# Attention and mixture-of-experts kernel: score products over all 128 rows with zeros beside each head's k, tile products spread between score waves, and q and k stored once

## The chip, the cores and the metric

The kernel runs on one core of a Trainium2 chip. The metric is the device time of one execution in microseconds (us): the median of three runs is 722.52 us, from 722.35 to 724.78. A change within 0.5% of that (3.6 us) is about what the measurement can't tell from no change.

## The reference

The input is four sequences of 512 tokens, 256 wide. An attention layer with 16 heads of 16 channels is followed by a layer of 32 experts, of which each token takes 8; both are wrapped in layer norms and added to the input:

```python
x = x + _layernorm(_L0_attn_ref(_layernorm(x), Wqkv, Wo))
x = x + _layernorm(_L0_ffn_ref(_layernorm(x), wg, w1, v1, w2))
# attention: rotary q and k, causal softmax
scores = jnp.einsum('bhqd,bhkd->bhqk', q, k) / math.sqrt(D)
attn = jax.nn.softmax(jnp.where(causal, scores, -jnp.inf), axis=-1)
op = jnp.einsum('bhqk,bhkd->bhqd', attn, v)
# experts: top 8 of softmax(x @ wg.T), weights divided by their sum
h = jax.nn.silu(x @ w1[e]) * (x @ v1[e]);  out += weight * (h @ w2[e])
```

## The kernel before

There are 16 tiles of 128 tokens, and 16 groups G of four heads (four groups to a sequence). The instructions of each engine are written out by hand: every engine walks through the same numbered slots H, from -56 on, and tables at the head of the file say in which slot a step of a tile, a score wave or an expert step stands. Each engine works in order, and semaphores tie them together, so a slot has no fixed length.

**Tiles (`project`).** For tile t: layer norm on DVE with its power on POOL, two transposes on PE, the product for q and k (512 columns, L879), the product for v (256 columns, L879), the rotary multiplications on DVE (L696, L698) and their sum on POOL (L417), four transposes back (L909, called the turn). ACT then makes a rounded high part `qkTh` and DVE the rest `qkTl`; each is 16 rows to a head. The precision of a 32-bit product comes from three terms that stand below each other in 48 rows: high by high, high by low, low by high. The copies are written to `qk_dram`: q as (high, low, high), k as (high, high, low), so six stores of 128 KB to a tile, three on ACT's queue and three on SP's (`spill_high`, `spill_rest`).

**Groups.** `load_stacks(G)` on SP waits until all of a sequence's stores have landed and brings a group's 48 rows to a head into `qs` and `ks`: the even heads of a pair in rows 0 to 47, the odd ones in rows 64 to 111. Rows 48, 49 and 112, 113 are two more terms: the row maxima of the scores beside q, ones beside k.

**Waves.** The triangle of a group's scores is cut into five waves. `scores(n)` (L944) puts one wave into two PSUM banks, one for each head parity, and DVE takes the row maxima (`maxima`, L721, L725); there is one such pair of banks after the first waves, so `scores(n)` waits for the maxima of wave n-1. When a group's five waves are through, its maxima are cut in two parts, turned on PE (L951), copied and put by SP into `qs`. `weigh(n)` (L971) makes the transposed scores less the maxima, ACT takes the exponential (L536), and `weigh_values` (L986) multiplies by v. `scores` runs LEAD = 9 waves ahead of `weigh`. Both add a causal mask by a bf16 product (L919) in the early waves. A wave has 1024 moving columns: two products of 512, four of 256, or two of 384 and two of 128, always one for either parity:

```python
WAVES = [[(0, 3, 0)], [(0, 2, 0), (0, 0, 384)], [(0, 1, 0), (1, 1, 256)], [(1, 3, 0)], [(1, 2, 0), (1, 0, 384)]]
rows, L = slice(64 * par, 64 * par + TERMS), P * (r + 1)
last = nc.tensor.matmul(S[:, par, col:col + L], qs[rows, k, h, r * P:(r + 1) * P], ks[rows, k, h, 0:L], ...)
```

**After that.** `close(T)` makes the output projection, both norms and the router of a tile. From slot 72 on, 96 expert steps, one to two slots, have six gate products and six up products of 512 columns (L1047) and twelve down products of 256 (L1079); the waves of slots 72 to 158 stand between them.

Seven tiles are projected before slot 0; the other nine follow one to five slots, from slot 0 to 45. Ten slots hold five waves, one group and two tiles, and repeat.

## Time and profile before

| | us |
|---|---|
| median of three runs | 722.52 |
| the profiled execution | 724.26 |
| its span, first to last instruction | 722.5 |
| PE busy | 670.5 (93%) |
| DVE busy | 502.5 (70%) |
| POOL busy | 457.6 (63%) |
| ACT busy | 324.6 (45%) |
| granted TensorE clock, mean | 0.96 |

PE is TensorE's products, PEld its weight loads, SP the engine that issues most transfers. A busy share is a mean over stages that differ, so the stages are read one by one; a granted clock of 1.00 is 2.4 GHz and 0.50 is 1.2 GHz. The span has four stages: up to the first `weigh` at 52.88 us; the waves beside nine tiles, up to slot 40 at 134.17; the waves beside the first four closes, up to slot 72 at 198.09; and the expert steps.

### The profile page before, as it was taken

The numbers are of one execution on the slowest core, as the hardware profiler recorded it, in microseconds if no ns is written. First come the engines' busy times: TensorE is split into PE (matmuls) and PEld (weight loads), VectorE is DVE, ScalarE is ACT, GpSimd is POOL, SyncE is SP. The second block draws the span as 40 slices with busy tenths as digits, with TensorE's granted clock in tenths as the row PEclk, the third lists the DMA queues.
The fourth block names the chain that finished last, engine by engine and source line by source line (L and its number), as shares of the span: only waits on it lengthen the run. The fifth ranks groups of instructions, "written<-read, shape, count | busy, mean of one in ns | idle before, by whom it ended". The sixth has DMA issues, their size and how long they took to land.

```text
span 722.5 us, 11639 instructions
## 1 busy us (share of the span) xinstructions
PE 670.5 (93%) x3988; PEld 490.1 (68%) x3988; DVE 502.5 (70%) x870; ACT 324.6 (45%) x544; POOL 457.6 (63%) x399
## 2 busy tenths in 40 slices
PE   6868888989799999999999999999999999999995
PEld 3524455445366777777776777788788878788885
DVE  4775666547577876778787875667865576867775
ACT  2313344435354545554564555544534444544432
POOL 2311111145156678687587979668989988898872
PEclk9968999969799999999999999999999999999999
DMA  3885555552245526252723324344443445454530
GB/s 120 223 231 132 152 137 145 141 147 46 49 136 136 154 77 179 83 154 78 190 90 123 111 75 147 113 122 165 145 127 125 140 137 169 133 188 149 163 98 29
DMA packets 78158, 94.98 MB, mean 131 GB/s; under 512 B 8692, under 2 KB 51188, under 8 KB 78100
## 3 DMA queue, kind: packets, MB, share of 16 engines
q1 hardware_dynamic: 64576, 86.96, 42.0%
q10 hardware_dynamic: 13524, 7.28, 3.5%
q8 instruction: 32, 0.52, 0.3%
q14 instruction: 26, 0.21, 0.1%
HBM read 78.94 MB, written 14.94 MB: 130 GB/s over the span
## 4 chain that ended last, share of the span: by engine, by line
PE 71%; DVE 9%; POOL 8%; issue 6%; ACT 2%; DMA 2%; SPq 1%; ACTq 0%; DVEq 0%; POOLq 0%
PE GU L1047 31%; PE AC L1079 15%; PE AC L879 6%; PE OB L986 5%; PE SW L971 4%; POOL qkTl L463 3%; DVE negmax L725 2%; PE SW L944 2%; PE SIDE L879 2%; POOL w13l L454 2%; PE GU L944 1%; PE SIDE L873 1%; PE SIDE L909 1%; DMA ks<-qk_dram 1%; PE GU L919 1%
## 5 line engine op out<-in xcount | busy, mean ns | idle before, releaser
L463 POOL TENSOR_TENSOR qkTl<-rope_cos,qkTh 128x512 fp32r<-128x512 f32 x96 | 131.1, 1365 | 75.6 <-ACT qkTh L597 75.4
L1047 PE MATMUL GU<-xh,w13h 128*128 128x512 f32 x384 | 159.7, 416 | 4.0 <-DVE rope_cos L796 2.8
L1047 PE MATMUL GU<-xl,w13h 128*128 128x512 f32 x384 | 151.6, 395 | 0.0
L1047 PE MATMUL GU<-xh,w13l 128*128 128x512 f32 x384 | 151.4, 394 | 0.0
L454 POOL TENSOR_TENSOR w13l<-w13f,w13h 128x768 fp32r<-128x768 f32 x64 | 127.1, 1986 | 18.5 <-ACT w13h L582 18.5
L536 ACT ACTIVATE probs<-SW 128x1024 f32<-128x1024 f32 x80 | 82.1, 1026 | 116.5 <-PE SW L971 114.4
L800 DVE TENSOR_TENSOR rope_cos<-rope_cos,wqkv_sb 128x512 f32<-128x512 f32 x96 | 122.6, 1277 | 3.3
L591 ACT ACTIVATE rope_cos<-GU 128x512 f32<-128x512 f32 x96 | 57.4, 598 | 146.9 <-PE GU L1047 138.7
L796 DVE SCALAR_TENSOR_TENSOR rope_cos<-rope_cos,GU 128x512 f32<-128x512 f32 x96 | 65.4, 682 | 49.2 <-ACT rope_cos L591 49.2
L1047 PEld LDWEIGHTS GU<-xh,w13h 128*128 128x128 f32 x384 | 72.4, 189 | 23.6 <-DVE rope_cos L796 4.8
L1047 PEld LDWEIGHTS GU<-xh,w13l 128*128 128x128 f32 x384 | 72.2, 188 | 17.1
L1047 PEld LDWEIGHTS GU<-xl,w13h 128*128 128x128 f32 x384 | 72.5, 189 | 10.8
L805 DVE TENSOR_TENSOR rope_cos<-rope_cos,GU 128x512 f32<-128x512 f32 x96 | 65.9, 686 | 19.2 <-PE GU L1047 13.2
L417 POOL TENSOR_TENSOR rope_cos<-rope_cos,sin_xnT 128x512 f32<-128x512 f32 x16 | 20.7, 1295 | 77.2 <-DVE sin_xnT L698 77.2
L1079 PE MATMUL AC<-w2h,qkTh 128*128 128x256 f32 x384 | 65.9, 293 | 0.3 <-ACT qkTh L597 0.3
L597 ACT CAST qkTh<-rope_cos 128x512 fp32r<-128x512 f32 x96 | 58.8, 613 | 12.6 <-DVE rope_cos L805 12.4
L457 POOL TENSOR_TENSOR w2l<-w2f,w2h 128x768 fp32r<-128x768 f32 x32 | 63.5, 1985 | 1.2 <-ACT w2h L584 1.2
L1079 PEld LDWEIGHTS AC<-w2h,qkTh 128*128 128x128 f32 x384 | 55.6, 189 | 10.3 <-issue 3.4
L1079 PE MATMUL AC<-w2h,qkTl 128*128 128x256 f32 x384 | 61.7, 283 | 0.2 <-POOL qkTl L463 0.2
L1079 PE MATMUL AC<-w2l,qkTh 128*128 128x256 f32 x384 | 61.4, 282 | 0.0
L879 PE MATMUL AC<-wqkv_sb,sin_xnT 128*128 128x512 f32 (+1 forms) x128 | 56.2, 570 | 3.3 <-ACT sin_xnT L513 2.3
L582 ACT CAST w13h<-w13f 128x768 fp32r<-128x768 f32 x64 | 53.5, 836 | 1.9 <-issue 1.9
(122 smaller groups left out, 974.8 us busy)
## 6 DMA issues: line engine op xcount, KB each, us to landing
w13f<-w SPq DMA_DIRECT2D x64, 384.0 KB, 3.3
w2f<-w SPq DMA_DIRECT2D x32, 384.0 KB, 3.5
wqkv_sb<-gT_dram SPq DMA_DIRECT2D x64, 192.0 KB, 3.3
wqkv_sb<-gT_dram SPq DMA_DIRECT2D x64, 128.0 KB, 3.5
qk_dram<-qkTh ACTq DMA_DIRECT2D x48, 128.0 KB, 2.8
qs<-qk_dram SPq DMA_DIRECT2D x30, 192.0 KB, 3.7
ks<-qk_dram SPq DMA_DIRECT2D x30, 192.0 KB, 4.6
qk_dram<-qkTl SPq DMA_DIRECT2D x32, 128.0 KB, 3.2
```

What stands on the lines that cost most here:

```text
L454: nc.gpsimd.tensor_tensor(w13l[:, r % 2, c], w13f[:, c], f32(w13h[:, r % 2, c]), ALU.subtract).then_inc(w_split[c], 1)
L457: nc.gpsimd.tensor_tensor(w2l[:, r % 2], w2f[:], f32(w2h[:, r % 2]), ALU.subtract).then_inc(w_split[c], 1)
L463: nc.gpsimd.tensor_tensor(hidl[:, s % 2], hid[:, s % 2], f32(hidh[:, s % 2]), ALU.subtract).then_inc(hidl_ready, 1)
L536: nc.scalar.activation(probs[:, n % RING], SW[:], ACTF.Exp).then_inc(exp_done, 1)
L591: nc.scalar.activation(hid[:, s % 2], GU[:, 0], ACTF.Tanh, scale=0.5).then_inc(tanh_ready, 1)
L597: nc.scalar.copy(hidh[:, s % 2], hid[:, s % 2]).then_inc(hidh_ready, 1)
L796: nc.vector.scalar_tensor_tensor(hid[:, s % 2], hid[:, s % 2], 1.0, GU[:, 0], ALU.add, ALU.mult).then_inc(silu_ready, 1)
L800: nc.vector.tensor_tensor(hid[:, s % 2], hid[:, s % 2], gateB[:, s % GRING], ALU.mult).then_inc(gated, 1)
L805: nc.vector.tensor_tensor(hid[:, s % 2], hid[:, s % 2], GU[:, 1], ALU.mult).then_inc(hid_ready, 1)
L879: last = nc.tensor.matmul(dst, a[:, c], w[:, c], start=(c == 0), stop=(c == KC - 1))
L1047: last = nc.tensor.matmul(GU[:, part], w[:, r % 2, kc, (2 * j + part) * P:(2 * j + part + 1) * P], xx[:, kc, t0:t0 + SEQ], start=(kc == 0 ...
L1079: last = nc.tensor.matmul(AC[:, k // 2, (k % 2) * EMB:(k % 2 + 1) * EMB], hh[:, s % 2, k * P:(k + 1) * P], w[:, r % 2, j, :], start=(s % P ...
```

## The change

**Products over all rows.** `ks` has one more dimension for the parity. The even head's k lies in rows 0 to 49 of its copy and the odd head's in rows 64 to 113 of the other, with zeros in all other rows, so `scores` and `weigh` multiply over 128 rows, and the other head's q meets zeros. The zeros are set once by memsets on POOL and DVE at the start and on POOL between the tiles; before a slot of `qs` is filled again, SP copies zeros over the four rows of old maxima (`clear_maxima`).

**Stores and loads.** `qk_dram` keeps two copies, not three; a load takes 32 rows and 16 rows in two transfers. A group has eight load transfers and two clearing ones where it had four. For groups 0 and 1 ACT issues the odd heads' half. The load of x for tiles 8 to 11 stands five slots later.

**Order.** LEAD is 8; the first eight waves keep their slots. In the slots from 0 on, the v product stands one slot later and the turn one earlier; the turn of tile 6 stands in slot -7. DVE has the rotary step ahead of the maxima. The first maxima are turned in slot -8, ahead of wave 5. The first four closes start at slot 45 instead of 46. PE starts with three products of zeros.

```diff
-LEAD = 9
+LEAD = 8
-TURN_QK = [7 if t < BEFORE_W and t != 3 else 5 for t in range(TILES)]
-TURN_MAX = [10 * G - 5 if G else -7 for G in range(GROUPS)]
-CLOSE_AT = [46 + 4 * i for i in range(4)] + [start + 5 * i for start in (88, 126, 178) for i in range(4)]
+TURN_QK = [7] * 3 + [5] + [7] * (BEFORE_W - 5) + [15] + [4] * (TILES - BEFORE_W)
+TURN_V = [2] * BEFORE_W + [3] * (TILES - BEFORE_W)
+SCORES_AT = [2 * n - 17 if n < LEAD else 2 * (n - LEAD) + 1 for n in range(NWAVE * GROUPS)]
+TURN_MAX = [10 * G - 5 if G else -8 for G in range(GROUPS)]
+CLOSE_AT = [45 + 4 * i for i in range(4)] + [start + 5 * i for start in (88, 126, 178) for i in range(4)]
-X_AT = {-22: 2, 5: 3}
+X_AT = {-17: 2, 5: 3}
...
-        ks = sb("ks", [P, SLOTS_STACK, 2, SEQ], F32R)
+        ks = sb("ks", [P, SLOTS_STACK, 2, 2, SEQ], F32R)
...
+                engine.dma_start(f32(stack[row:row + 2 * HD, k]), both[par, :, 2 * g:2 * g + 2]).then_inc(s_load[k], 16)
+                engine.dma_start(f32(stack[row + 2 * HD:row + TERMS, k]), high[par, :, 2 * g:2 * g + 2]).then_inc(s_load[k], 16)
...
+            nc.vector.memset(probs[:, 0, 0], 0.0).then_inc(s_zero, 1)
+            nc.vector.memset(f32(qs[:, 1]), 0.0).then_inc(s_blank[1], 1)
+            for h in range(2):
+                nc.vector.memset(f32(ks[:, 1, h]), 0.0).then_inc(s_blank[1], 1)
...
+            for i in range(3):
+                nc.tensor.matmul(GU[:, 0], probs[:, 0, 0, 0:P], probs[:, 0, 0], start=True, stop=True)
...
-                        rows, L = slice(64 * par, 64 * par + TERMS), P * (r + 1)
-                        last = nc.tensor.matmul(S[:, par, col:col + L], qs[rows, k, h, r * P:(r + 1) * P],
-                                                ks[rows, k, h, 0:L], start=(n >= EARLY and e == 0), stop=True, skip_group_check=True)
+                        L = P * (r + 1)
+                        last = nc.tensor.matmul(S[:, par, col:col + L], qs[:, k, h, r * P:(r + 1) * P],
+                                                ks[:, k, h, par, 0:L], start=(n >= EARLY and e == 0), stop=True, skip_group_check=True)
```

On PE, from slot 10 on, before: the turn (L909) and the product for q and k stand ahead of one wave's scores, and the product for v (L879, 256 columns) ahead of the next.

```order
L909 MATMUL SIDE<-ident_f,rope_cos 128x128 x4
L879 MATMUL AC<-wqkv_sb,sin_xnT 128x512 x2
L919 MATMUL GU<-mask_b,ident_b 128x256 x2
L944 MATMUL GU<-ks,qs 128x384 x2
L944 MATMUL GU<-ks,qs 128x128 x2
L919 MATMUL SW<-ident_b,mask_b 128x2x128 x2
L971 MATMUL SW<-qs,ks 128x384 x2
L971 MATMUL SW<-qs,ks 128x128 x2
L994 MATMUL OB<-ident_f,oT 128x128 x4
L879 MATMUL AC<-wqkv_sb,sin_xnT 128x256 x2
L873 MATMUL SIDE<-ident_f,xn 128x128 x2
```

The same place now (L949 is the old L879, L1013 the scores, L1039 `weigh`, L1062 the old L994).

```order
L949 MATMUL AC<-wqkv_sb,sin_xnT 128x512 x2
L989 MATMUL GU<-mask_b,ident_b 128x128 x2
L1013 MATMUL GU<-ks,qs 128x512 x2
L989 MATMUL SW<-ident_b,mask_b 128x2x128 x2
L1039 MATMUL SW<-qs,ks 128x384 x2
L1039 MATMUL SW<-qs,ks 128x128 x2
L1062 MATMUL OB<-ident_f,oT 128x128 x4
L943 MATMUL SIDE<-ident_f,xn 128x128 x2
L989 MATMUL GU<-mask_b,ident_b 128x256 x2
L1013 MATMUL GU<-ks,qs 128x384 x2
L1013 MATMUL GU<-ks,qs 128x128 x2
L949 MATMUL AC<-wqkv_sb,sin_xnT 128x256 x2
```

The v product has moved behind the next wave's scores, and the turn of the tile before has gone from here to the slot ahead of it.

On DVE over the same waves, before: a wave's maxima and the two cuts (L733, L735) stand ahead of the rotary step (L696, L698).

```order
L725 TENSOR_REDUCE negmax<-GU 128x2 x2
L733 CAST maxhl<-negmax 128x2x8
L735 TENSOR_TENSOR maxhl<-negmax,maxhl 128x2x8
L696 TENSOR_TENSOR rope_cos<-AC,rope_sb 128x512
L698 TENSOR_TENSOR sin_xnT<-AC,rope_sb 128x256 x2
L659 BN_STATS ln_stat<-xt 128x6
L662 BN_AGGR ln_mv<-ln_stat 128x2
L664 TENSOR_SCALAR ln_var<-ln_mv 128x1
L725 TENSOR_REDUCE negmax<-GU 128x2
```

Now (L749, L751 rotary; L778, L782 maxima; L790, L792 cuts):

```order
L749 TENSOR_TENSOR rope_cos<-AC,rope_sb 128x512
L751 TENSOR_TENSOR sin_xnT<-AC,rope_sb 128x256 x2
L782 TENSOR_REDUCE negmax<-GU 128x2
L711 BN_STATS ln_stat<-xt 128x6
L714 BN_AGGR ln_mv<-ln_stat 128x2
L716 TENSOR_SCALAR ln_var<-ln_mv 128x1
L782 TENSOR_REDUCE negmax<-GU 128x2 x2
L790 CAST maxhl<-negmax 128x2x8
L792 TENSOR_TENSOR maxhl<-negmax,maxhl 128x2x8
```

The rotary step has moved ahead of the maxima of the wave that is scored right behind the product for q and k.

SP's queue around the loads of group 1, before (L308, L313 stores; L295 x; L328 loads):

```order
L308 DMA qk_dram<-qkTh 128x2x128
L313 DMA qk_dram<-qkTl 128x2x128 x2
L295 DMA xt<-x 128x4x256
L328 DMA qs<-qk_dram 48x2x512 x2
L328 DMA ks<-qk_dram 48x2x512 x2
```

And now (L331 stores; L300, L301 loads; L317 x):

```order
L331 DMA qk_dram<-qkTl 128x2x128 [waits qkTl_ready]
L331 DMA qk_dram<-qkTl 128x2x128
L300 DMA qs<-qk_dram 32x2x512 [waits s_spill_low1,s_blank1,s_spill_high1,s_spill_high0,s_spill_low0]
L301 DMA qs<-qk_dram 16x2x512
L300 DMA ks<-qk_dram 32x2x512
L301 DMA ks<-qk_dram 16x2x512
```

One store and the load of x are gone from ahead of it; the odd heads' four transfers stand on ACT's queue.

## Rows read from the trace of the kernel before

**Rows 1.** Windows by stage: stretch, length, busy by engine, granted clock, DMA share, GB/s.
```profile
0.00:52.88 52.88, 37.18 (x151) 20.99 (x151) 34.95 (x81) 11.76 (x25) 13.87 (x19) 0.88 0.67 191
52.88:134.17 81.29, 72.38 (x430) 39.68 (x430) 51.20 (x105) 32.56 (x50) 14.36 (x16) 0.89 0.56 139
113.81:134.17 20.36, 18.43 (x120) 10.05 (x119) 12.39 (x25) 8.44 (x13) 3.04 (x3) 0.92 0.53 137
134.17:198.09 63.92, 54.92 (x374) 29.32 (x372) 38.17 (x89) 27.37 (x47) 21.72 (x24) 0.81 0.38 94
198.09:467.53 269.44, 265.45 (x1657) 193.95 (x1658) 202.31 (x350) 141.81 (x229) 199.93 (x199) 1.00 0.43 122
```

**Rows 2.** PE's timeline among the expert steps: start, length, line, tiles, shapes, count.
```profile
210.08 0.39 PE L1047 MATMUL GU<-xh,w13l 128*128 128x512 f32 x1
210.40 0.50 PE L944 MATMUL SW<-ks,qs 48*128 48x256 f32 x4
210.83 0.74 PE L1079 MATMUL AC<-w2h,qkTh 128*128 128x256 f32 x4
211.41 0.64 PE L1079 MATMUL AC<-w2l,qkTh 128*128 128x256 f32 x4
211.89 0.64 PE L1079 MATMUL AC<-w2h,qkTl 128*128 128x256 f32 x4
...
219.33 0.50 PE L971 MATMUL SW<-qs,ks 50*128 50x512 f32 x2
219.76 0.50 PE L1047 MATMUL GU<-xh,w13h 128*128 128x512 f32 x1
220.10 0.39 PE L1047 MATMUL GU<-xl,w13h 128*128 128x512 f32 x1
220.33 0.39 PE L1047 MATMUL GU<-xh,w13l 128*128 128x512 f32 x1
```

**Rows 3.** PE's timeline in a stretch at half clock.
```profile
184.11 0.79 PE L944 MATMUL GU<-ks,qs 48*128 48x384 f32 x4
184.83 0.39 PE L951 MATMUL OB<-ident_f,maxhl 128*32 128x128 f32 x1
```

**Rows 4.** Chain of waits: four products of 128 columns.
```profile
16.20 0.45 PE SW L909 x4
```

**Rows 5.** PE's waits from 113.81 to 134.17: who, total, times, longest.
```profile
PE GU L919 <- DVE negmax L725: 1.4, 1, 1.4
```

**Rows 6.** PE's timeline: the product for q and k, twice.
```profile
117.01 1.88 PE L879 MATMUL AC<-wqkv_sb,sin_xnT 128*128 128x512 f32 x4
...
126.23 3.29 PE L879 MATMUL AC<-wqkv_sb,sin_xnT 128*128 128x512 f32 x4
```

**Rows 7.** DVE's timeline: the rotary step, and what follows it.
```profile
121.23 0.69 DVE L696 TENSOR_TENSOR rope_cos<-AC,rope_sb 128x512 f32<-128x512 f32 x1
...
122.50 0.42 DVE L659 BATCH_NORM_STATS2 ln_stat<-xt 128x6 f32<-128x256 f32 x1
```

**Rows 8.** DVE's timeline before 52.88; in brackets the idle time before and its releaser.
```profile
1.02 0.48 DVE L654 MEMSET OB<- 128x512 f32 x1
...
4.37 0.43 DVE L659 BATCH_NORM_STATS2 ln_stat<-xt 128x6 f32<-128x256 f32 x1 [2.35 <-DMA xt<-x]
...
41.22 0.69 DVE L704 TENSOR_TENSOR qkTl<-SW,qkTh 128x512 fp32r<-128x512 f32 x1 [1.70 <-DMA qk_dram<-qkTl]
...
44.48 1.29 DVE L725 TENSOR_REDUCE negmax<-GU 128x2 f32<-128x768 f32 x2 [0.30 <-PE GU L944]
```

**Rows 9.** SP's timeline: the issue of group 1's q loads.
```profile
39.16 1.19 SPq L328 DMA_DIRECT2D qs<-qk_dram  x2
```

**Rows 10.** PE's timeline: wave 5, the turned maxima, the first weigh.
```profile
47.20 0.39 PE L919 MATMUL AC<-mask_b,ident_b 128*128 128x128 bf16 x2 [2.77 <-DMA ks<-qk_dram]
...
48.25 0.39 PE L951 MATMUL OB<-ident_f,maxhl 128*32 128x128 f32 x1
...
52.87 0.79 PE L971 MATMUL SW<-qs,ks 50*128 50x512 f32 x2
```

More of the change, by code:

```diff
@@ L279, in place, with wait_stacks, load_half @@
             return s // PARTS, s // PER, s % PER // PARTS, s % PARTS
+        def wait_stacks(engine, G):
+            for r in range(2):
+                engine.wait_ge(s_spill_high[r], 32 * QT // 2 * (G // PERB + 1))
+                engine.wait_ge(s_spill_low[r], 32 * QT // 2 * (G // PERB + 1))
+            wait(engine, weigh_psum, NWAVE * (G - SLOTS_STACK + 1))
+            if G < SLOTS_STACK:
+                engine.wait_ge(s_blank[G], 3)
+            alone(engine)
+        def load_half(engine, G, par):
+            b, g, k = G // PERB, G % PERB, G % SLOTS_STACK
+            for which in range(2):
+                both = qk_dram[b, which].rearrange("(a r d) m t -> r (d m) a t", r=2, d=HD)
+                high = qk_dram[b, which, :, which].rearrange("(a r d) t -> r d a t", r=2, d=HD)
+                row = 64 * par
+                stack = ks[:, :, :, par] if which else qs
+                engine.dma_start(f32(stack[row:row + 2 * HD, k]), both[par, :, 2 * g:2 * g + 2]).then_inc(s_load[k], 16)
+                engine.dma_start(f32(stack[row + 2 * HD:row + TERMS, k]), high[par, :, 2 * g:2 * g + 2]).then_inc(s_load[k], 16)
         @block.sync
@@ new lines, in clear_maxima @@
+            def clear_maxima(G):
+                if G >= SLOTS_STACK:
+                    for par in range(2):
+                        row, other = 64 * par + TERMS, 64 * (1 - par)
+                        sp.dma_start(f32(qs[row:row + 2, G % SLOTS_STACK]), f32(ks[other:other + 2, G % SLOTS_STACK, :, par])
+                                     ).then_inc(s_load[G % SLOTS_STACK], 16)
+            def load_stacks(G):
+                wait_stacks(sp, G)
+                clear_maxima(G)
+                for par in ((0,) if G < 2 else (0, 1)):
+                    load_half(sp, G, par)
@@ L406, in _, with blank @@
         def _(pool):
+            def blank(k, part):
+                if part == 0:
+                    nc.gpsimd.memset(f32(qs[:, k]), 0.0).then_inc(s_blank[k], 1)
+                else:
+                    nc.gpsimd.memset(f32(ks[:, k, part - 1]), 0.0).then_inc(s_blank[k], 1)
+            for part in range(3):
+                blank(0, part)
             pool.wait_ge(s_prep, 1)
@@ L491, in _ @@
                     project(t, step)
+                    if step == 2 and t < 6:
+                        blank(2 + t // 3, t % 3)
                 for T, step in at_slot(H, CLOSE_AT):
@@ L642, in _ @@
                     close(T, step)
+                for G, step in at_slot(H, LOAD_AT[:2]):
+                    if step == 0:
+                        wait_stacks(act, G)
+                        load_half(act, G, 1)
                 if H in GATES_AT:
@@ L1094, in _ @@
                         transpose_output(n // NWAVE - 1)
[L1095 to L1099 removed]
+                if H in SCORES_AT:
+                    scores(SCORES_AT.index(H))
+                if H in TURN_MAX:
+                    transpose_maxima(TURN_MAX.index(H))
                 for s, step in at_slot(H, STEP_AT):
[L1101 removed]
+                    if step == (0 if s else -1) and s < STEPS:
                         gate_product(s)
```

151 lines of the change are left out of this document (76 added, 75 removed).

## The prediction

> **What bounds the kernel now.** I read the page's 40 slices first, for the places where PE is not full or its clock not whole, then the windows by stage, PE's timeline within a stage, its waits, and the chain of waits up to the first `weigh`. In the windows [rows 1] the reader is to compare the length of a stretch with PE's busy time and the granted clock. From 198.09 to 467.53, where expert steps and waves share PE, PE is busy 265.45 of 269.44 us at a clock of 1.00: whatever shortens PE's work there shortens the kernel. From 52.88 to 134.17 (four periods of ten slots) PE is idle 8.9 of 81.29 us and the clock is 0.89, so about 22% of that time, 18 us, runs at 1.2 GHz. From 134.17 to 198.09 PE is idle 9.0 of 63.92 us at 0.81, so some 24 us run at half clock. In these two stages neither engine is full; what ends last is a loop in which `scores` waits for the maxima of the wave before and DVE waits for those scores. Up to 52.88 PE is idle 15.7 us and the chain runs through the stores of q and k and the loads of the groups. From 467.53 on there are no waves and the diff changes nothing.
>
> **Products over 128 rows: -8.8 us.** What does a wave cost PE today? Between expert products, one of 512 columns starts 0.23 us after the other (220.10 to 220.33), and four of 256 take 0.48 (211.41 to 211.89) [rows 2]. The four score products of 256 start 0.32 after the gate product before them, so 0.09 is lost on the way in; 0.43 passes until the down products start, and the first four of these take 0.58 instead of 0.48, so 0.10 is lost on the way out. For two of 512 (219.33) it is 0.43, and 0.34 instead of 0.23 behind them. Either way a visit costs 0.62 to 0.63 us. It is 1024 columns, which at 2.4 GHz would be 0.43 one after the other, so this row doesn't tell whether the two heads, in rows 0 to 63 and 64 to 127, run side by side. The stretch at half clock does [rows 3]: the same 1024 columns pass in 0.72 us, and one after the other they would need 0.85. So they do run side by side today, the visit streams only 512 columns' time, and it loses the rest on entering, on loading weights with nothing before them to hide it, and on leaving.
>
> Over 128 rows the heads go one after the other, but like the products around them. A wave of two 512 then costs 2 x 0.23 = 0.46, of four 256 0.48. Of two 384 and two 128, the former lie between 0.12 and 0.23 each, 0.175 by columns, and the latter at 0.11 (four in 0.45 [rows 4]): 0.58. Two of five waves save 0.17 us, one 0.14, two 0.04: 0.11 on average. From slot 72 there are 44 `weigh` and 35 `scores` visits: 79 x 0.11 = 8.8 us, all on PE's path. Bounds: -13 if the 128-column products also keep the pace by columns (0.46 to 0.48 for each wave), -4 if other engines take half. The early visits have a bf16 mask product of full height ahead of them and save little; I put 0.4 us into each period below.
>
> The Trainium skill, TensorEngine Tiling (Array Packing), speaks for both sides. Under Theoretical Speedup it promises up to twice the speed for contractions of at most 64 rows, which this change gives up; under Key Properties it says that a change of tiling mode drains the engine, which this change takes away. By the first alone the change would add 0.21 us to a visit (a rival below), by the second it would remove the 0.20 lost at the ends; the rows show both, and the ends together with the uncovered load weigh more.
>
> **Tile products between the scores: -11 us.** One period is 20.36 us long with PE idle 1.93 [rows 1]. Of this, 1.4 is one wait for the maxima [rows 5]: the rotary step, 1.27 us from 121.23 to 122.50 [rows 7], and a norm stand ahead of these maxima while PE has nothing but a wave to do. The period also has a stretch at half clock: the same product for q and k takes 3.29 us in it and 1.88 outside [rows 6], which costs 1.4. Without both the period would be 17.0, and 16.6 with the wave saving. The new order puts the v product, the turn or the other tile's product between any two waves' scores. One new wait arises: behind the product for q and k of an even tile, DVE does the rotary step (1.27) and then the maxima (up to 1.29 [rows 8]), and PE has only `weigh`, four transposes of the output and two of x until the next scores, about 2.0 us; I estimate 0.6 us of idle time from that. So 17.2 a period, 3.1 us less, 12.6 in four. The first period begins at half clock behind an idle PE, which I take to stay (1.4): -11. Bounds: -17 if all idle time (8.9) and half of the 18 us at half clock go, 0 if the clock falls as before and the waits only move. That the clock rises with the idle time gone is my choice: in this trace the half-clock stretches follow the waits.
>
> **First closes: -5 us.** From 134.17 to 198.09 the loss is 9.0 idle and up to 12 from the clock. Here the norms of the closes, not the tiles, are mixed with the maxima; the change moves closes by one slot, lets y go ahead of the maxima, and takes a third of ACT's stores away. A quarter of the 21 is my estimate, since the chain of a close itself (product, norm, product, norm, router) stays. Bounds: -15 and +2.
>
> **Up to the first `weigh`: -4.5 us.** Wave 5 waits 2.77 us for group 1's keys, until 47.20, and the first maxima are turned only behind it, at 48.25; `weigh` follows at 52.87 [rows 10]. The loads of group 1 are issued from 39.16 [rows 9]. The turn now stands ahead of wave 5, so it waits for the first five maxima alone. These end at 45.77 now, and before them DVE idles 1.70 us on a store of tile 4 and spends 0.69 on tile 6's low part [rows 8], whose turn goes to slot -7. That gives 45.77 - 2.39 = 43.4, the cuts and the turn at about 43.9 instead of 48.25, and 4.4 us earlier for `weigh`; the third fewer stores make it 4.5. Against it: ACT now stands in its queue until the stores of the first sequence have landed, then issues four loads, and behind it wait the copies of tiles 4 to 6, hence PE's products for tile 6. PE waited 15.7 us in this stage, so I cost it at nothing; if it decides, the gain is gone. For group 1, ACT's half of the loads stands behind tile 5's stores. At the start DVE has a memset of 512 and three of 1024 more; 512 took 0.48 [rows 8], so about 3.4 us, of which 2.35 lie in the wait for x [rows 8]: the first norm comes 1.0 us later. The three products of zeros may return that by a higher clock in the first product; the two together at zero. Bounds: -8 and +1.
>
> **At no cost.** A group has ten transfers to issue instead of four, at some 0.6 us each [rows 9], two tiles two fewer: 16 in a period of 17 us instead of 12 in 20, and loads stand 16 slots ahead of their scores. It costs once SP's queue fills a period. With LEAD 8 the turn of the maxima still stands five slots ahead of `weigh`, about 8.5 us, and the way from turn to `weigh` took 4.6 [rows 10].
>
> **The sum.** The profiled execution took 724.26 us (span 722.5). 724.26 - 8.8 - 11 - 5 - 4.5 = 695.0. It ran 1.7 above the median of 722.52, so the forecast for the median is 693 us.
>
> **Rivals.**
> - *The loop stays the bound.* The waits move and the clock falls as before: the tile stage and the closes give nothing. For it: DVE is on the loop and gets no less work. Against: it is busy only 51.2 of 81.29 us [rows 1]. Then -8.8 and -4.5: 709 us.
> - *All waits and half-clock stretches go.* -8, -17, -15 and -9, or -49: 674 us. Against it: the close chain stays.
> - *Another engine takes over among the expert steps.* POOL is busy 199.93 and DVE 202.31 of 269.44 us there; if their order rather than their load decides, the 8.8 are lost: 702 us. Against it: PE idles 4.0 us in all of that stage.
> - *The second head's columns are paid in full.* If the ends and the uncovered load don't belong to the 64-row form and stay, each visit gains 0.21 us of streaming. With 160 visits that is +34 us, less the 20.5 of the other stages: 736 us. From 0.13 us a visit on, the kernel is slower than before. Against it: the products around a visit show neither loss.
>
> **How the numbers follow.** Forecast 0.55 (its own range 684 to 703), loop 0.20, all waits gone 0.12, another engine 0.08, second head 0.05. The range 681 to 709 holds the forecast, the engine case and nearly all of the loop case, and leaves out some 0.18. 0.5%, 3.6 us, is about what can't be told from no change. Faster by more: all but the last and a little of the loop case, 0.92; same 0.03; slower 0.05.
>
> **What would show it.** A visit among the expert steps in 0.46 to 0.58 us with 0.23 on either side; the stage between the weigh of slot 72 and that of slot 158 shorter by 8 to 9 us; a period of ten slots near 17 us, a clock near 1.00 in it, and no wait over 1 us for maxima; the first `weigh` near 48 us. The forecast is wrong if the half-clock stretches come back in each period, if PE waits for DVE or POOL between expert products, or if PE stands for the copies of tile 6 until after 48 us.

## The result and the profile after

The changed kernel takes 713.99 us (median of 4 runs, 708.98 to 715.88), the one before 723.65 us on the same chip (4 runs, 722.35 to 725.50). The ratio is 0.9857, with a 95% interval from 0.9829 to 0.9885. It is faster, but by a third of the 29.5 us that were forecast (722.52 to 693), and 714 lies outside the range of 681 to 709. The profiled execution took 715.88 us, its span 714.1. The four runs differ with the granted clock: 0.980, 0.981, 0.987 and 0.992 go with 715.88, 715.65, 712.33 and 708.98 us, so the stages below are those of the longest of the four, 1.9 us above the median.

The windows by stage, cut at the same places as in [rows 1] (the `weigh` of slots 0, 40, 72 and 158; the third row is the last full period before slot 40). Columns: stretch, length, busy time of PE, PEld, DVE, ACT, POOL, granted clock, DMA share, GB/s.

```profile
0.00:50.88 50.88, 39.64 (x152) 23.70 (x152) 36.12 (x80) 11.50 (x25) 21.87 (x28) 0.93 0.54 150
50.88:120.22 69.34, 65.13 (x435) 44.04 (x434) 50.79 (x108) 32.36 (x51) 14.56 (x16) 1.00 0.59 146
102.58:120.22 17.64, 16.97 (x120) 11.31 (x119) 12.13 (x25) 8.25 (x13) 3.10 (x4) 1.00 0.51 130
120.22:182.93 62.71, 52.68 (x374) 37.48 (x372) 37.14 (x87) 28.49 (x48) 21.77 (x24) 0.89 0.34 89
182.93:459.11 276.18, 262.69 (x1655) 215.71 (x1656) 204.50 (x353) 141.81 (x229) 197.65 (x199) 0.99 0.41 119
```

Read against [rows 1], the preamble is 2.0 us shorter (forecast 4.5), the tile stage 11.95 (forecast 11), the closes 1.2 (forecast 5), and the expert stage is 6.7 us **longer** (forecast 8.8 shorter). What lies behind slot 158 is unchanged (254.97 before, 254.99 after). So the stage to look at is the expert stage, and there two columns: PE is busy 2.8 us less, but idle 13.5 us where it was idle 4.0. One shift lies in the cut itself: the first gate product stands in slot 71 now, not in 72, so six products (180.88 to 182.28, 1.4 us) have gone from this stage into the closes, where they fill time in which PE waited before (2.2 us in front of the `weigh` of slot 72). With the same products in it, the expert stage is 8.1 us longer.

Which waits are these? PE's waits in that stage: who waits for whom, total us, times, longest.

```profile
PE GU L1115 <- DVE rope_cos L856: 7.3, 8, 1.3
PE SIDE L1107 <- DVE rope_sb L850: 2.5, 2, 1.5
PE SW L1039 <- DVE negmax L782: 2.5, 4, 1.0
```

Before, the first of these (the gate product, which waits for `gate_silu`) took 0.6 us, once:

```profile
PE GU L1047 <- DVE rope_cos L796: 0.6, 1, 0.6
```

Eight waits in eight groups: something that comes once in a group stands ahead of `gate_silu` on DVE. DVE's timeline around one of them (start, length, line, operation, shapes, idle before):

```profile
216.65 0.70 DVE L774 TENSOR_TENSOR SW<-SW,mask_s 128x512 f32<-128x512 f32 x1 [1.78 <-PE SW L1013]
217.39 1.29 DVE L782 TENSOR_REDUCE negmax<-SW 128x2 f32<-128x768 f32 x2
218.71 0.28 DVE L790 CAST maxhl<-negmax 128x16 fp32r<-128x16 f32 x1
219.03 0.33 DVE L792 TENSOR_TENSOR maxhl<-negmax,maxhl 128x16 f32<-128x16 f32 x1
219.46 0.26 DVE L801 RECIPROCAL o_inv<-OB 128x16 f32<-128x16 f32 x1
219.76 0.42 DVE L803 TENSOR_TENSOR attn<-OB,o_inv 128x256 f32<-128x256 f32 x1
220.10 0.68 DVE L856 SCALAR_TENSOR_TENSOR rope_cos<-rope_cos,GU 128x512 f32<-128x512 f32 x1
```

and PE's at the same time:

```profile
219.32 0.63 PE L1039 MATMUL SW<-qs,ks 128*128 128x256 f32 x4
220.92 0.47 PE L1115 MATMUL GU<-xh,w13h 128*128 128x512 f32 x1 [0.97 <-DVE rope_cos L856]
```

The last wave's mask and maxima (L774, L782), their cut (L790, L792) and the normalisation of the group before (L801, L803) stand in one row, 3.45 us, ahead of `gate_silu` (L856). In the kernel before, with LEAD 9, the last wave and its cut fell into one slot and the normalisation into another, two slots on. With LEAD 8 both fall into slots 3 of ten. PE's next gate product stands for it.

### The profile page after: what moved, and what is told of

Same layout as the page of the kernel before. It is cut to its first block, busy times and chain, and to the rows that moved or that the text cites. A ratio compares the mean times of both kernels' runs of the same rounds, so it can differ in the third digit from the quotient of the medians.

```text
span 714.1 us, 11721 instructions
## 1 busy us (share of the span) xinstructions
PE 660.7 (93%) x3992; PEld 527.2 (74%) x3992; DVE 504.5 (71%) x874; ACT 325.3 (46%) x545; POOL 463.8 (65%) x408
## 4 chain that ended last, share of the span: by engine, by line
PE 66%; DVE 15%; issue 8%; POOL 7%; ACT 2%; ACTq 0%; DMA 0%; DVEq 0%; SPq 0%; POOLq 0%
PE GU L1115 28%; PE AC L1147 13%; PE OB L1054 5%; PE AC L949 5%; DVE negmax L782 4%; PE SW L1039 4%; POOL qkTl L488 3%; PE SW L1013 2%; PE SIDE L949 2%; POOL w13l L479 2%; PE GU L1013 2%; DVE rope_cos L856 1%; DVE SW L774 1%; DVE rope_cos L860 1%; PE GU L989 1%
## 5 line engine op out<-in xcount | busy, mean ns | idle before, releaser
L488 POOL TENSOR_TENSOR qkTl<-rope_cos,qkTh 128x512 fp32r<-128x512 f32 x96 | 132.6, 1381 | 83.8 <-ACT qkTh L637 83.6
L1115 PE MATMUL GU<-xh,w13h 128*128 128x512 f32 x384 | 157.8, 411 | 10.4 <-DVE rope_cos L856 9.5
L860 DVE TENSOR_TENSOR rope_cos<-rope_cos,wqkv_sb 128x512 f32<-128x512 f32 x96 | 121.0, 1260 | 3.3
L856 DVE SCALAR_TENSOR_TENSOR rope_cos<-rope_cos,GU 128x512 f32<-128x512 f32 x96 | 65.5, 682 | 47.8 <-ACT rope_cos L631 47.8
L1115 PEld LDWEIGHTS GU<-xh,w13l 128*128 128x128 f32 x384 | 72.5, 189 | 17.2
L1115 PEld LDWEIGHTS GU<-xl,w13h 128*128 128x128 f32 x384 | 72.8, 190 | 11.6
L1147 PE MATMUL AC<-w2h,qkTh 128*128 128x256 f32 x384 | 63.6, 287 | 0.3 <-ACT qkTh L637 0.3
L1039 PE MATMUL SW<-qs,ks 128*128 128x512 f32 (+3 forms) x256 | 57.3, 336 | 2.5 <-DVE negmax L782 2.5
L774 DVE TENSOR_TENSOR SW<-SW,mask_s 128x512 f32<-128x512 f32 (+1 forms) x37 | 21.8, 589 | 45.0 <-PE SW L1013 44.7
```

Source lines behind the costliest of these rows:

```text
L488: nc.gpsimd.tensor_tensor(hidl[:, s % 2], hid[:, s % 2], f32(hidh[:, s % 2]), ALU.subtract).then_inc(hidl_ready, 1)
L856: nc.vector.scalar_tensor_tensor(hid[:, s % 2], hid[:, s % 2], 1.0, GU[:, 0], ALU.add, ALU.mult).then_inc(silu_ready, 1)
L860: nc.vector.tensor_tensor(hid[:, s % 2], hid[:, s % 2], gateB[:, s % GRING], ALU.mult).then_inc(gated, 1)
L1039: last = nc.tensor.matmul(SW[:, par, col:col + N], ks[:, k, h, par, j * P:(j + 1) * P], qs[:, k, h, j * P:], start=(n >= POOLED and e == 0 ...
L1115: last = nc.tensor.matmul(GU[:, part], w[:, r % 2, kc, (2 * j + part) * P:(2 * j + part + 1) * P], xx[:, kc, t0:t0 + SEQ], start=(kc == 0 ...
L1147: last = nc.tensor.matmul(AC[:, k // 2, (k % 2) * EMB:(k % 2 + 1) * EMB], hh[:, s % 2, k * P:(k + 1) * P], w[:, r % 2, j, :], start=(s % P ...
```

## The experiments

**1. The cut behind gate_silu.** Theory: DVE's order costs the expert stage its gain. Rival: the row form does.

```
-                if H in SCORES_AT[NWAVE - 1::NWAVE]:
+                if H in SCORES_AT[NWAVE - 1::NWAVE] and H < 72:
                     cut_maxima(...)
...                  (normalise, gate_silu)
+                if H in SCORES_AT[NWAVE - 1::NWAVE] and H >= 72:
+                    cut_maxima(...)
```

> The kernel after, with one change in VectorE's order: from slot 72 on the maxima are cut in two parts (cut_maxima) behind gate_silu of the same slot, not ahead of it. Theory A (the changed kernel's expert steps wait for VectorE, because the last wave's maxima, their cut and the normalisation now stand in one slot ahead of gate_silu): TensorE's wait for rope_cos in front of the gate product (7.3 us in 8, one for each group) falls below 2 us, the expert stage shortens by 5 to 7 us, and the whole kernel takes 706 to 709 us where the one after takes 714. Rival B (the stage is longer because the 128-row products or the second head's zero columns cost more than was reckoned, and the waits only stand where TensorE would be late anyway): the waits go, but the time stays within 2 us of the kernel after. Rival C (order on VectorE is not what ends those waits, but ScalarE or GpSimd ahead of it): the waits stay.

Measured: 710.40 us (709.38 to 711.36), ratio to before 0.9821 [0.9808, 0.9834]. The waits for `gate_silu` fell from 7.3 us in 8 to 1.3 in 3, and the expert stage from 276.18 to 272.11 us. The waits were the order's, as the theory has it. The gain is smaller than expected because other waits grew: in front of the turned maxima (0.6), of `weigh` (3.3 in place of 2.5), of `weigh_values` (1.1 in place of 0.3) and of the gates' turn (2.8 in place of 2.5).

**2. Cut and normalisation behind gate_silu.** `normalise` moves in the same way, behind the cut.

```
-                if H % 2 and n % NWAVE == 1 and 1 <= n // NWAVE <= GROUPS:
+                if H % 2 and n % NWAVE == 1 and 1 <= n // NWAVE <= GROUPS and H < 72:
                     normalise(n // NWAVE - 1)
...                  (gate_silu, the late cut)
+                if H % 2 and n % NWAVE == 1 and 1 <= n // NWAVE <= GROUPS and H >= 72:
+                    normalise(n // NWAVE - 1)
```

> As the one before, and the normalisation too stands behind gate_silu from slot 72 on. Theory A: another 0.66 us in a group goes from ahead of gate_silu; since the wait that is left without the cut is under 0.3 us in a group, this brings 0 to 2 us more: 705 to 708 us. It could give some back if the cut, which is now followed by the normalisation, turns late or if the output's bank comes free later: then 708 to 711. Rival B: within 2 us of the kernel after.

Measured: 708.03 us (707.91 to 708.30), ratio 0.9789 [0.9776, 0.9802]; expert stage 270.90 us. So the order alone is worth 5.3 us of that stage and 6 of the total. Of the 5.3, 2.9 are PE's idle time (13.5 to 10.6) and 2.4 its busy time. The larger part of the latter is clock: in the kernel after, right behind the first wait for `gate_silu`, PE runs at 1.2 GHz from 190.0 to 193.4 us, and products that stand 0.23 apart elsewhere stand 0.42 apart.

```profile
189.40 0.50 PE L1115 MATMUL GU<-xh,w13h 128*128 128x512 f32 x1 [0.84 <-DVE rope_cos L856]
...
190.35 0.63 PE L1115 MATMUL GU<-xh,w13h 128*128 128x512 f32 x1
190.77 0.63 PE L1115 MATMUL GU<-xl,w13h 128*128 128x512 f32 x1
```

The same stretch stands behind the same wait in experiments 5 and 6, which keep this order, and not in experiments 1, 2 and 8, which change it. (Experiment 3 keeps the order too, with 64 rows: it has the wait and no such stretch behind it.) PE's waits in the stage, by the same view:

```profile
PE SIDE L1111 <- DVE rope_sb L850: 2.9, 2, 1.8
PE OB L1024 <- DVE attn L803: 2.7, 3, 1.0
PE SW L1043 <- DVE negmax L782: 2.3, 3, 1.0
```

No wait for `gate_silu` is left in the list; the turn of the maxima (L1024) now waits for the normalisation, as feared. And the stage is still longer than before (269.44), though PE works 5 us less in it: PE is idle 10.6 us.

**3. The row form taken back in the changed kernel.**

```
+                        rows = slice(64 * par, 64 * par + TERMS)
-    ... qs[:, k, h, r * P:(r + 1) * P], ks[:, k, h, par, 0:L]
+    ... qs[rows, k, h, r * P:(r + 1) * P], ks[rows, k, h, par, 0:L]
...  (weigh alike, with ROWS)
```

> The kernel after with its score and weight products over 64-row slices again, as the kernel before has them (the first head's over rows 0 to 63, the second's over 64 to 127; the tile products between the scores, the slots of the closes and the stores stay as after). It tells what the 128-row form alone is worth in the changed kernel. Theory A (the form gains 0.06 to 0.17 us at each visit as read from the trace after, some 6.5 us over the 79 visits of the expert stage, and the loss in that stage is VectorE's): 4 to 8 us slower than after, since in one slot of five TensorE waits for VectorE anyway: 718 to 722 us. Rival B (the form is a loss): 2 to 8 us faster than after, 706 to 712.

Measured: 724.55 us (11 runs, 723.36 to 727.84), ratio 1.0026 [1.0012, 1.0039]: 10.6 us slower than the kernel after, more than either theory said. And not where it was looked for. The stages (tile stage, closes, experts):

```profile
50.36:122.97 72.61, 69.65 (x434) 37.89 (x433) 50.49 (x106) 32.72 (x52) 14.54 (x16) 0.94 0.53 137
122.97:190.63 67.66, 59.46 (x373) 31.50 (x371) 37.24 (x87) 28.21 (x48) 21.71 (x24) 0.77 0.31 83
190.63:467.85 277.22, 264.89 (x1656) 193.02 (x1656) 202.16 (x353) 141.47 (x229) 198.13 (x199) 1.00 0.39 119
```

The expert stage differs by 1.0 us; the tile stage by 3.3 and the closes by 5.0, at a granted clock of 0.94 and 0.77 where the kernel after has 1.00 and 0.89. The 128-row form pays by the clock, ahead of the experts. (Among the experts the 1.0 is too small for the form: the kernel after has the half-clock stretch of experiment 2 there, this one has none.) And with 64 rows all the rest of the change brings nothing: 724.55 us against 723.07 before.

**4. The cut in the normalisation's slot, in the kernel before.**

```
+                if H % 2 and n % NWAVE == 1 and 0 <= n // NWAVE + 1 < GROUPS and H >= 76:
+                    cut_maxima(n // NWAVE + 1)
                 if H % 2 and 0 <= n + LEAD < LAST_WAVE:
                     maxima(n + LEAD)
...              (the old place: only for H < 76)
```

> The kernel before (64-row products, its own order), with one change in VectorE's order: from slot 76 on the cut of the maxima stands one slot pair later, in the slot of the normalisation, ahead of the maxima of that slot and of gate_silu, as the two stand together in the kernel after. Theory A: in one slot of five gate_silu comes 1.1 us later, TensorE waits for it in front of the gate product of the next step for 0.5 to 0.9 us in a group where it waits 0.6 us in all now; 8 groups make 4 to 7 us more than the kernel before, 727 to 730 us. Rival B (a cut in that slot costs nothing because TensorE has enough other work queued there): within 1.5 us of the kernel before.

Measured: 724.60 us (12 runs), ratio 1.0015 [1.0005, 1.0024], +1.5 us; expert stage 270.09 (+0.65), waits for `gate_silu` 1.2 us in 2. Theory A missed, and the time is the 1.5 us that rival B allowed. The trace shows why the experiment was weak: ahead of that slot's maxima DVE is idle 1.37 us until the scores end, and the cut ran in this gap.

```profile
228.29 0.17 DVE L733 CAST maxhl<-negmax 128x16 fp32r<-128x16 f32 x1
...
230.03 0.43 DVE L717 TENSOR_TENSOR SW<-SW,mask_s 128x256 f32<-128x256 f32 x1 [1.37 <-PE SW L946]
```

So it doesn't reproduce the clash. What it shows: a cut is harmless ahead of the scores' end. That it costs time behind the maxima is experiment 1's.

**5. Group 1's loads on SP alone.**

```
-                for par in ((0,) if G < 2 else (0, 1)):
+                for par in ((0,) if G < 1 else (0, 1)):
                     load_half(sp, G, par)
...
-                for G, step in at_slot(H, LOAD_AT[:2]):
+                for G, step in at_slot(H, LOAD_AT[:1]):
```

> The kernel after, with the second half of group 1's load issued by SP behind the first half, not by ScalarE (LOAD_AT[:1] on ScalarE, group 0 alone). In the kernel after, ScalarE issues its half from 38.91 to 41.95 us, SP its own from 36.10 to 37.84; wave 5 waits for that load until 46.44, and the first weigh, behind it in TensorE's order, starts at 50.88. Theory A (the first weigh comes late by this one issue queue): SP issues the half by 39.6, wave 5 starts near 44, the first weigh between 48.8 and 49.5 us, and the whole is 1.4 to 2.1 us shorter than after. Rival B (the first weigh is set by the maxima's own chain: turned at 44.3, copied, stored by 46.5 and landed near 49): the load is earlier, the first weigh moves by less than 0.7 us.

Measured: 709.59 us (708.00 to 710.66), ratio 0.9811 [0.9792, 0.983]. The first `weigh` starts at 47.68 instead of 50.87, more than the theory's 1.4 to 2.1 us. Wave 5 now follows the turned maxima without a wait, and from these to the first `weigh` it takes 4.83 us in place of 6.54: 1.7 us, which is what the theory said. The other 1.5 lie ahead of the edit: the turned maxima come at 42.85 instead of 44.33, because the kernel after, in its profiled execution, ran at 1.2 GHz from 9.1 to 12.5 us and this one didn't. The first product for q and k, in the kernel after and here:

```profile
8.73 3.44 PE L949 MATMUL AC<-wqkv_sb,sin_xnT 128*128 128x512 f32 x4 [0.46 <-ACT sin_xnT L552]
```

```profile
8.74 1.98 PE L949 MATMUL AC<-wqkv_sb,sin_xnT 128*128 128x512 f32 x4 [0.46 <-ACT sin_xnT L552]
```

That stretch is not the edit's: experiments 8, 10 and 11 have the same loads, and the first two lack it (turned maxima at 42.87 and 42.86), the third has a longer one (45.18); experiment 3, with the loads of the kernel after, lacks it as well (42.88). The close stage was 1.8 us shorter too (60.95), though nothing in it was edited: executions with the same close stage (after, 1, 2 and 5) lie between 60.95 and 62.71, at a clock of 0.89 to 0.94.

**6. y behind the maxima again for the first four closes.**

```
-                for T, step in at_slot(H, CLOSE_AT[:QT]):
-                    post_norm(T, step)
                 if H in SCORES_AT:
                     maxima(SCORES_AT.index(H))
...
-                    if T >= QT:
-                        post_norm(T, step)
+                    post_norm(T, step)
                     close(T, step)
```

> The kernel after, with y of the first four closes computed behind the maxima of the slot, as in the kernel before (post_norm for T below 4 in its old place in VectorE's order). In the kernel after TensorE waits for maxima 5.8 us in 5 waits of the close stage, which is 62.71 us long, and VectorE waits 2.7 us in 4 for GpSimd's power ahead of these. Theory A (that wait stands ahead of the maxima): the waits for maxima fall to 2 to 4 us and the stage shortens by 1.5 to 3 us. Rival B (the closes are held by their own chain, and y later makes the next transpose later): the waits for maxima fall, but waits for y or its sum in front of the transposes take their place, the stage changes by less than 1 us either way.

Measured: 708.78 us (708.28 to 709.28), ratio 0.9802 [0.9786, 0.9818]. The close stage:

```profile
119.76:176.09 56.33, 47.49 (x374) 32.63 (x372) 36.87 (x87) 28.49 (x48) 21.77 (x24) 1.00 0.37 99
```

6.4 us shorter than in the kernel after, twice what theory A said: 1.2 of PE's idle time is gone, and 5.2 of its busy time, with the clock at 1.00 instead of 0.89. PE's waits for the maxima fell from 5.8 to 4.4 us, less than theory A had it; most of the gain is clock. It is more than what executions differ by: the four with y ahead of the maxima take 60.95 to 62.71 us, the four with y behind (6, 8, 10 and 11) 56.25 to 57.28, at 0.97 to 1.00. In the kernel after, DVE's rows read

```profile
147.27 0.54 DVE L830 TENSOR_SCALAR vs<-AC,post_mv,post_rstd 128x256 f32<-128x256 f32 x1 [0.68 <-POOL post_rstd L448]
147.73 1.22 DVE L782 TENSOR_REDUCE negmax<-GU 128x2 f32<-128x1024 f32 x1
```

four times: y waits 0.7 us for POOL's power, the maxima behind it, and PE's next scores behind these.

**7. The row form taken back in the kernel of experiment 2**, where PE does not wait for `gate_silu`: the edits of 2 and 3 together.

> The kernel with cut and normalisation behind gate_silu (708.0 us), with its products over 64-row slices again. It tells what the 128-row form is worth among the experts when TensorE does not wait for gate_silu. Theory A (the form saves TensorE 0.06 to 0.08 us at a visit: its busy time in the expert stage is 260.3 us there and 264.9 in the 64-row form of the kernel after): the expert stage becomes 4 to 6 us longer than the 270.9 us of that kernel, and the stages before it, by their half-clock stretches, 6 to 9 us; 718 to 724 us in all. Rival B (TensorE's waits take up what the form saves, as in the kernel after, where it was worth 1.0 us in the expert stage): the expert stage changes by less than 2 us, 714 to 717 in all.

Measured: 720.96 us (12 runs, 718.50 to 723.72), 12.9 more than with 128 rows. By stage the 64-row form costs 1.3 us up to the first `weigh`, 1.8 in the tile stage, 5.7 in the closes and 2.8 among the experts (273.67 to 270.90), where PE's busy time differs by 5.0 and 2.2 of it are lost to waits: between the two theories. The closes and the experts:

```profile
122.19:189.14 66.95, 57.90 (x374) 31.21 (x372) 37.23 (x87) 28.26 (x48) 21.77 (x24) 0.80 0.32 84
189.14:462.81 273.67, 265.27 (x1655) 193.14 (x1655) 198.40 (x353) 142.02 (x229) 200.16 (x199) 1.00 0.40 120
```

```profile
119.06:180.27 61.21, 51.04 (x374) 36.12 (x372) 37.15 (x87) 28.44 (x48) 21.73 (x24) 0.92 0.33 91
180.27:451.17 270.90, 260.31 (x1655) 213.81 (x1656) 200.41 (x353) 141.89 (x229) 199.43 (x199) 1.00 0.40 121
```

(64 rows first, then 128.) A visit between expert products in both, first 64 rows:

```profile
240.50 0.40 PE L1121 MATMUL GU<-xh,w13l 128*128 128x512 f32 x1
240.83 0.50 PE L1045 MATMUL SW<-qs,ks 50*128 50x512 f32 x2
241.26 0.50 PE L1121 MATMUL GU<-xh,w13h 128*128 128x512 f32 x1
241.60 0.40 PE L1121 MATMUL GU<-xl,w13h 128*128 128x512 f32 x1
```

```profile
231.56 0.40 PE L1119 MATMUL GU<-xh,w13l 128*128 128x512 f32 x1
231.79 0.63 PE L1043 MATMUL SW<-qs,ks 128*128 128x512 f32 x2
232.26 0.40 PE L1119 MATMUL GU<-xh,w13h 128*128 128x512 f32 x1
232.49 0.40 PE L1119 MATMUL GU<-xl,w13h 128*128 128x512 f32 x1
```

From the start of the product before to that of the second behind it: 1.10 us and 0.93. The loss at both ends that [rows 2] showed is gone (0.23 on either side). From its second period on, the tile stage has a clock of 1.00 in both forms and a period of 17.78 us in the 64-row form (86.65 to 104.43) and 17.64 in the other, so the period's gain from 20.36 is the new order's, not the form's. Most of what the 64-row form costs in this stage it costs in the first period (17.78 against 16.33), which has half-clock stretches with 64 rows and none with 128.

**8. The three edits together** (2, 5 and 6).

> The three edits together: cut and normalisation behind gate_silu from slot 72, group 1's load on SP, y of the first closes behind the maxima. If each theory holds and the stages add up: 708.0 less 1.4 to 2.1 less 1.5 to 3, thus 703 to 705 us. If neither the load nor y is what its stage waits for: 707 to 709.

Measured: 701.87 us (5 runs, 700.25 to 704.64), ratio 0.9709 [0.9688, 0.9731]: below both kernels. Added up against 713.99, the three parts (6.0, 4.4 and 5.2 us) would give 698.4. The four runs of the kernel after reach from 708.98 to 715.88 us, so the single parts are less certain than their digits; the stages carry the argument. The stages of the three together:

```profile
0.00:46.47 46.47, 37.19 (x152) 21.73 (x152) 35.75 (x80) 11.49 (x25) 21.87 (x28) 1.00 0.58 163
46.47:116.05 69.58, 65.11 (x435) 44.06 (x434) 51.02 (x108) 32.30 (x51) 14.57 (x16) 1.00 0.58 146
116.05:172.30 56.25, 47.53 (x374) 32.62 (x372) 36.86 (x87) 28.50 (x48) 21.80 (x24) 1.00 0.37 100
172.30:443.13 270.83, 260.38 (x1655) 213.78 (x1656) 200.45 (x353) 142.04 (x229) 199.64 (x199) 1.00 0.42 121
```

There is no half-clock stretch in any of the four, although PE is idle some 4.5 to 10.5 us in each. This execution, of 700.25 us and a mean clock of 0.996, is the shortest of the five; the longest had 0.990.

**9. These three edits with 64 rows** (the edit of 3 on top). Is it the waits or the form that sets the clock?

> The kernel with the three edits together (701.9 us, granted clock 0.996, none of its stages before the last under 1.00), with its products over 64-row slices again. It tells apart what held the clock up in that kernel. Theory A (the 64-row form: the half-clock stretches of the preamble and of the closes come back although the waits that were taken away stay away): clock near 0.97, expert stage 2 to 4 us longer, the stages before it 6 to 9 us longer, 711 to 715 us in all. Rival B (the waits alone: without them the clock stays at 1.00 in either form): clock above 0.99, expert stage 2 to 4 us longer, the stages before it at most 2 us, 704 to 708 us.

Measured: 715.50 us (6 runs, 710.96 to 716.16), clock 0.969 in the profiled execution. The first three stages:

```profile
0.00:49.81 49.81, 39.40 (x153) 21.64 (x153) 36.85 (x82) 11.60 (x26) 21.82 (x28) 0.89 0.56 158
49.81:120.91 71.10, 68.51 (x434) 37.17 (x433) 50.45 (x106) 32.71 (x52) 14.55 (x16) 0.96 0.55 140
120.91:185.17 64.26, 57.03 (x373) 29.77 (x371) 37.08 (x87) 28.22 (x48) 21.71 (x24) 0.81 0.34 87
```

The form, then, in the tile stage and the closes: same order, same edits, and the half-clock stretches are back; 1.5 and 8.0 us, and 2.9 among the experts (273.72). Up to the first `weigh` it is not shown for the whole 3.3 us: the turned maxima come 1.4 us later (44.25 to 42.87) by a stretch at 1.2 GHz from 8.2 to 11.6, long before the first scores at 36.9, and experiment 11, with 128 rows and the same program up to there, needs 49.73 us at 0.90. Theory A holds, with more than the 6 to 9 us that it gave the closes and what lies ahead of them.

**10 and 11. Two further steps on the three edits**: the maxima turned one slot later from group 8 on, and, on top of that, the gates of batches 1 to 3.

```
-TURN_MAX = [10 * G - 5 if G else -8 for G in range(GROUPS)]
+TURN_MAX = [(10 * G - 5 if G < 8 else 10 * G - 4) if G else -8 for G in range(GROUPS)]
...
-GT_AT = [at + 2 for at in GATES_AT]
+GT_AT = [at + 2 + (b > 0) for b, at in enumerate(GATES_AT)]
```

> The three edits together, and from group 8 on the maxima turned one slot later (slot 6 of ten, not 5). In the kernel with the three edits TensorE waits 2.7 us in 3 in front of that turn for the normalisation, now behind gate_silu. Theory A: these waits go and nothing takes their place, since four slots are left to the weigh: the expert stage shortens by 1.5 to 2.7 us, 699 to 700.5 us. Rival B: the turned maxima come late for weigh, or the time is lost at the next wait for VectorE: within 1 us.

> The kernel before this one, and the gates of batches 1 to 3 turned one slot later, since TensorE waits 2.8 us in 2 in front of these turns for VectorE's gates. Theory A: another 1.5 to 2.8 us: 697 to 699 us. Rival B: the gates' store and loads come late for the first expert step of the batch, or the wait only moves: within 1 us of the one before, or slower.

Measured: 699.88 us (699.80 to 701.56, ratio 0.9685 [0.967, 0.97]) and 702.86 us (700.55 to 703.08, ratio 0.9713). In the first the 2.7 us of waits in front of the turn are gone, but PE's waits for maxima in front of `weigh` rose from 2.2 to 3.7, and the expert stage shortened by 0.5 (270.30): rival B in the stage, and the median's interval overlaps that of the three edits. The second took 3.0 us longer. Its profiled execution has half-clock stretches near 11, 135 and 346 us that the first doesn't have, and the first two lie ahead of anything that the edit moves; up to slot 72 alone it is 4.0 us longer (176.56 to 172.55). In the expert stage the waits in front of the gates' turns (2.8 us) are gone, as theory A said, and PE's idle time fell from 9.7 to 7.2 us, but its busy time grew by 2.1 with the stretch near 346 us (the stage: 270.3 to 269.9). What the later gates are worth without that stretch stays open.

## Why the prediction went wrong

**Tile products between the scores: right in the mechanism, and the sum by two errors that cancel.** Forecast 17.2 us for a period and -11; measured 17.64 and -11.95 [rows 1]. Three periods are 0.44 us longer each than forecast; the first, which was to keep 1.4 us of half clock, kept none and took 16.42. That it lost its half clock is the form's doing (experiment 7), which the forecast had not counted on. The wait for maxima is 0.5 us where 0.6 was estimated, against 1.4 [rows 5], and the clock is 1.00 as chosen. For the other periods experiment 7 shows the cause as the prediction had it. The 0.4 us a period for the form was too much (0.14).

**Products over 128 rows: the failed step.** The visit of two 512 was priced rightly (1.10 and 0.93 less two neighbours of 0.23: 0.64 to 0.47 us; forecast 0.62 to 0.46), and that of 384 and 128 too (1.09 to 1.04 with its neighbours). Two things fail behind it. First, 79 x 0.11 takes one average for every place. Beside other neighbours a visit gains little or loses: two 512 behind `weigh_values` went from 0.850 to 0.887 us (median of 6), in front of the turned maxima, the one that has no wait in it, from 0.973 to 0.972. PE's work fell by 5.0, not 8.8 (experiment 7). Second, "all on PE's path" is wrong, though PE was busy 265.45 of 269.44 us [rows 1]. The rival of another engine's order was named and set aside on that very number, at 0.08. It happened: the order on DVE took 5.3 us (experiment 2), and what remains of PE's idle time grew from 4.0 to 10.6. The step that should have found that order is "At no cost": it followed LEAD 8 along the turn of the maxima to `weigh`, and not along DVE's queue, where the cut and the normalisation met in one slot ahead of `gate_silu`. 3.8 for the size, 5.3 for the order and 6.6 for the other waits make the 15.5 us between -8.8 and +6.7 (15.7 with rounding). The gate product that left the stage (1.4) is missing from this sum because, with the new order, the stage holds 1.3 us more of other PE time, one more visit of `scores` (0.5) among it.

The form was also priced at nothing where it was worth most. The prediction gave it 0.4 us a period and no term in the closes, and took the half-clock stretches to follow the waits. With 64 rows the closes are 5.0, 5.7 and 8.0 us longer (experiments 3, 7 and 9), in experiment 9 with less idle time of PE than with 128 rows (7.2 against 8.7 us) and a clock of 0.81 against 1.00.

The Trainium skill, TensorEngine Tiling (Array Packing), under Key Properties, says that a change of tiling mode drains the engine. Experiment 7 agrees where the neighbours are expert products: 0.17 us at a visit of two 512. The speed of up to twice that it gives for short contractions (Theoretical Speedup) has no counterpart in the times: the kernel with 64 rows is the slower one in all three pairs (experiments 3, 7 and 9).

**First closes: -5 forecast, -1.2 measured.** The edit "lets y go ahead of the maxima" was counted as a gain. It is a loss: y waits for POOL there, the maxima behind y, and the clock falls with it (0.89). Without it the stage takes 56.33 us (experiment 6), 7.6 less than before. But that is not the gain that was forecast from the moved slots and the fewer stores: with y behind the maxima and 64 rows the stage takes 64.26 us (experiment 9), where it took 63.92 before. So what the closes gained is the form's, by the clock.

**Up to the first weigh: -4.5 forecast, -2.0 measured.** The turned maxima came at 44.33 us, close to the forecast 43.9. But `weigh` stands in PE's order behind waves 5 to 7, and wave 5 stood until 46.44. The profile names no releaser for it ("issue"); experiment 5, in which the wait is gone, shows that it was group 1's load, of which ACT issued its half from 38.91 on, behind the stores:

```profile
38.91 1.34 ACTq L300 DMA_DIRECT2D qs<-qk_dram  x1
...
40.79 0.68 ACTq L300 DMA_DIRECT2D ks<-qk_dram  x1
```

```profile
46.44 0.27 PE L989 MATMUL AC<-mask_b,ident_b 128*128 128x128 bf16 x2 [1.83 <-issue]
...
50.87 0.72 PE L1039 MATMUL SW<-qs,ks 128*128 128x512 f32 x2
```

The prediction named ACT's queue and priced it at nothing. It cost 1.7 us behind the turn (experiment 5). The half clock from 9.1 to 12.5 us took 1.5 more in this execution, ahead of the turn; without it the turn would have come earlier than forecast (42.85), so that 44.33 is close to 43.9 partly by luck. In [rows 10] the wait for group 1 stood before the turn; taking it off the turn left it on `weigh`.

**What stays open.** Of the 6.6 us of other waits in the expert stage the runs explain 2.7 (the turn behind the normalisation, made by experiment 2's own edit). With 64 rows PE is idle 8.4 us there (experiment 7), so 4.4 of the 6.6 come with the new order in either form and 2.2 with the faster form. The rest, at the gates' turn, at `weigh` and at the transposes, was not taken apart between LEAD 8 and the closes' odd slots. What was undone singly is the form, the DVE order, the issue queue and y; the spread of the tile products was not. Its share rests on the 64-row period. Why some executions of one program have a half-clock stretch near 10 us, and others none, was not followed.

## What to carry to other kernels

When a lead or a slot table moves by one, write down for each engine which instructions now share a slot, and look for the one that another engine waits for behind them; a single meeting in a group cost here as much as the new product form saved PE in that stage. An engine that is busy 98% of a stage is not thereby the only one on its path: what is taken from it can turn into waits for the next one, so a saving there is an upper bound. Price a form by its neighbours, place by place, and look for what it does to the clock in the stages that wait. Before a stage's gain is put down to an edit, look whether the stage differs as much between executions in which the edit changes nothing.

## What the runs showed of the hardware

The granted clock went with the row form. In the tile stage it is 1.00 in all eight executions with 128 rows and 0.94 to 0.96 in the three with 64 rows and the new order (experiments 3, 7 and 9). In the closes it is 0.89 to 0.94 against 0.77 and 0.80 with y ahead of the maxima, and 0.97 to 1.00 against 0.81 with y behind. With all else the same (experiments 9 and 8) the stretch around the first `weigh` reads, 64 rows first (there the first `weigh` is 3.3 us later, hence the shift),

```profile
47.00:50.00 3.00, 3.00 (x17) 1.89 (x16) 2.73 (x5) 0.55 (x2) 0.00 (x0) 0.50 0.57 160
```

```profile
44.00:47.00 3.00, 2.80 (x20) 2.01 (x18) 3.00 (x5) 0.96 (x2) 0.33 (x1) 1.00 0.36 101
```

that is, 1.2 GHz with PE busy throughout in the one and 2.4 GHz with PE busy 2.80 of 3.00 us in the other. In all three pairs every run with 64 rows has a lower mean clock than every run with 128: 0.960 to 0.965 against 0.980 to 0.992, 0.961 to 0.968 against 0.984 to 0.988, and 0.969 to 0.979 against 0.990 to 0.996. The two kernels of a pair differ in nothing but the form of these products (two heads in one half of the rows each, or one after the other over all 128); what in the form the clock follows, the runs don't tell. Up to the first `weigh` the two forms overlap (0.90 to 1.00 with 128 rows, 0.89 to 0.91 with 64): experiments 8, 10 and 11, the same program up to there, have 1.00, 0.96 and 0.90 and reach the first `weigh` at 46.47, 47.41 and 49.73 us.

A small wait can cost more than itself by the clock: with y's four waits of 0.7 us out of the maxima's way (experiment 6) the stage came 6.4 us shorter, 5.2 of them in PE's busy time, as its clock went from 0.89 to 1.00. Against the four executions with y ahead of the maxima it is 4.6 to 6.4 us. The first wait for `gate_silu` (0.84 us, experiment 2) is followed by a half-clock stretch in the three executions with 128 rows that have it; the 128-row ones without the wait have none there. With 64 rows (experiment 3) the wait, of 1.04 us, has none behind it either.
